# Weight rows of a deformable convolution: joined products on VectorE, row ends summed on TensorE

### What is the reference?

```python
def reference(x, ...):
    x = x + L0(gn(x)); x = x + L1(gn(x)); x = x + L2(gn(x))
    return x + L3(gn(x))

def L3(inp):                      # C = 256, G = 16 groups, 9 taps, 32 x 32 pixels
    xproj = inp @ in_w + in_b
    x1 = gelu(layer_norm(depthwise3x3(inp)))
    offset = x1 @ off_w + off_b
    mask = softmax((x1 @ mask_w + mask_b), over the 9 taps)
    # px, py: pixel + tap + offset, for every pixel, group, tap
    samp = ((v00 * (1 - wx) + v01 * wx) * (1 - wy)
            + (v10 * (1 - wx) + v11 * wx) * wy)
    return einsum('hwpc,hwp->hwc', samp, mask) @ out_w + out_b
```

### Which lines change?

Both units of a pair that lie in the same half of the image and both have the step are multiplied by one VectorE instruction of 2688 elements; the others have one of 1344. Products lie as (unit, row, tap, 64) and no longer as (tap, row, 64). TensorE adds all nine rows: rows 0 to 7 fill a bank of 512 for each half of the partitions, and row 8 of both units goes into a third bank by one 64-column matmul over all 128 partitions for each unit, with a matrix that is the identity or the identity turned by 64. VectorE's sums of ends are gone, with the semaphore that kept them. ScalarE copies eight rows (512 elements) from each of two banks and row 8 from the third, after the last matmul. There are three slots instead of two, in other buffers, blanked by GpSimd at other times. The orders of all engines are new.

```diff
 ORDER: all five strings replaced
...
-        spread = hats_spread[:, 2 * HAT:].rearrange("p (t j e a) -> p t j e a", t=2, j=3, e=E)
-        partial = sb("partial", [P, 3 * E * HG + 2 * RUNS])
+        even_products = hats_spread[:, 2 * HAT:]
+        odd_products = sb("odd_products", [P, 2 * 3 * E * HG])
...
+        def products_of(n, step):
+            cubes = even_products if (n * FIRST_STEP[TWOS] + step) % 2 == 0 else odd_products[:, :]
+            return cubes.rearrange("p (x e j a) -> p x e j a", x=2, e=E, j=3)
...
 TensorE, rows_of_weights
-                        for j, source, to in ((1, slice(0, E * HG), slice(0, E * HG)), (0, slice(HG, E * HG), slice(0, (E - 1) * HG)),
-                                              (2, slice(0, (E - 1) * HG), slice(HG, E * HG))):
+                        for j, source in ((1, slice(0, E)), (0, slice(0, E)), (2, slice(0, E - 1))):
                             for x, k in steps_of(w, step):
                                 for a in range(2):
                                     rows_in = slice(a * SIDE, (a + 1) * SIDE)
-                                    mm = pe.matmul(ps[turned(x, a), 4 + a, to], ident[rows_in, rows_in], planes[rows_in, j, source],
...
+                                    to = slice((source.start + j) * HG, (source.stop + j) * HG)
+                                    pe.matmul(ps[turned(x, a), 4 + a, to], ident[rows_in, rows_in], products[rows_in, x, source, j, :],
+                                              start=(k == 0 and j == 1), stop=(done and j == 2), skip_group_check=True)
+                        for x, k in steps_of(w, step):
+                            mm = pe.matmul(ps[:, last_row_bank[n], x * HG:(x + 1) * HG], cst_("turned" if x else "ident"), products[:, x, E - 1, 2, :],
+                                           start=(step == 0 and x == steps_of(w, 0)[0][0]), stop=done, skip_group_check=True)
                         mm.then_inc(s_read, 1)
...
 VectorE, rows_of_weights
+                    def multiply(units, o):
+                        of_y, of_x = ([f[i] for f in units] for i in range(2))
+                        apart = lambda aps: [[aps[-1].offset - aps[0].offset, len(aps)]]
+                        rows_y = bass.AP(of_y[0].tensor, of_y[0].offset, [list(of_y[0].ap[0])] + apart(of_y) + [[TAPS * HG, E], [1, 3 * HG]])
+                        same_x = bass.AP(of_x[0].tensor, of_x[0].offset, [list(of_x[0].ap[0])] + apart(of_x) + [[0, E], [1, 3 * HG]])
+                        return build(vec.tensor_tensor(o.rearrange("p x e j a -> p x e (j a)"), rows_y, same_x, ALU.mult))
...
-                        for x, k in steps_of(w, step):
-                            if k > 0:
-                                yield
-                                ve.wait_ge(s_wb, max(made[x], summed[x]))
-                                every = slice(0, P)
-                                summed[x] = build(vec.tensor_tensor(ends(cube[x], every), ends(cube[x], every), ends(last[x], every), ALU.add))
+                        if as_one(w, step):
+                            multiply([factors(2 * w + x, k) for x, k in steps_of(w, step)], products)
+                        else:
+                            for x, k in steps_of(w, step):
+                                multiply([factors(2 * w + x, k)], products[:, x:x + 1])
...
 ScalarE, rows_of_weights
-                            last = act.activation(bass.AP(o.tensor, o.offset, [list(o.ap[0]), [(D - 1) * RUN, 2]] + skew),
-                                                  bass.AP(kept.tensor, kept.offset, [list(kept.ap[0]), list(kept.ap[1]), [G, YI], [1, G]]),
-                                                  ACT.Copy)
-                    last.then_inc(s_ends, 1)
-                    yield
                     ac.wait_ge(s_read, n * FIRST_STEP[TWOS] + FIRST_STEP[w + 1])
+                    for half in range(2):
...
+                        act.activation(bass.AP(o.tensor, o.offset + (D - 1) * RUN, [list(o.ap[0]), [RUNS, 2]] + skew),
+                                       bass.AP(sums.tensor, sums.offset, [list(sums.ap[0]), [(1 - 2 * half) * HG, 2], [G, YI], [1, G]]), ACT.Copy)
                     for a in range(2):
                         o = slot[:, a, :]
-                        act.activation(bass.AP(o.tensor, o.offset + RUN, [list(o.ap[0]), [RUN, D - 2]] + skew),
-                                       bank(4 + a, (D - 2) * HG).rearrange("p (d i g) -> p d i g", d=D - 2, i=YI), ACT.Copy).then_inc(s_wrow, 1)
+                        act.activation(bass.AP(o.tensor, o.offset, [list(o.ap[0]), [RUN, D - 1]] + skew),
+                                       bank(4 + a).rearrange("p (d i g) -> p d i g", d=D - 1, i=YI), ACT.Copy).then_inc(s_wrow, 1)
```

More of the change, by code:

```diff
@@ L85, in steps_of, with as_one @@
     return [(x, step - STEPS[w] + len(TAPS_NEAR[2 * w + x])) for x in range(2) if step - STEPS[w] + len(TAPS_NEAR[2 * w + x]) >= 0]
-MULTIPLIED, MADE, SUMMED = [0] * UNITS, [], []
+def as_one(w, step):
+    return len(steps_of(w, step)) == 2 and 2 * w // D == (2 * w + 1) // D
+MULTIPLIED, MADE = [0] * UNITS, []
 _at = 0
@@ L94 @@
         for _x, _k in steps_of(_w, _step):
-            _at += 1
+            if _x == 0 or not as_one(_w, _step):
+                _at += 1
             MULTIPLIED[2 * _w + _x] = _at
         MADE[-1].append(_at)
-        _at += sum(_k > 0 for _, _k in steps_of(_w, _step))
-    SUMMED.append(_at)
+BUILT = MADE[-1][-1]
 MULTIPLIED = list(accumulate(MULTIPLIED, max))
@@ L121 @@
     "sync":
-        "s S2 W s S2 s S X S s S3 s W s W s W N s N W s W2 X W N W N X W w2 X w2 X2 n w2 n w X2 n x2 w2 x w n x5",
+        "S9 s8 W7 s N3 W2 X2 N W w2 X2 w2 X2 w2 n3 w X x2 w x w2 n x4",
     "tensor":
[3 rows of a table removed]
+        "F S f S3 s2 S s2 S s S3 s2 S s S4 s S2 s3 S4 s S s S s2 S3 s S s S s S s S s S2 s3 S2 s3 S2 s4 S4 s3 S2 s S7 s2 "
+        "S s2 S5 s2 S4 s8 P W2 P W s W2 s2 W3 s2 W s4 W12 P2 p W2 p w2 X2 w2 X w X2 w3 X w X2 w2 p X w p X w X w2 X w6 x "
+        "w2 x11",
     "vector":
[7 rows of a table removed]
[4 rows of a table added]
     "scalar":
-        "F f F S f S3 s S s3 S2 s2 S s S L s S4 s5 S7 s S2 s S3 s2 S s S2 s S2 s2 S2 s5 S H3 s2 H S H s2 W2 s2 W2 H "
-        "W H W s H W3 s H W3 H W2 h W2 h3 X W2 X w2 X2 h w2 h X w2 h X w h w3 X h X w2 h w4 x w x w l x2 l x4",
+        "F2 S2 f2 S3 s5 S3 s2 S4 s S s5 S7 s S2 s S4 s3 S4 s4 S2 s4 S H2 s2 H2 S s2 W H s2 W H2 W H2 s W2 H W h W h2 s h2 "
+        "W2 w h X2 w X2 w X2 h3 w2 h X2 w4 x2 l x2 l x4",
     "gpsimd":
-        "F f S3 s S s S5 s W S3 s4 S s5 S2 s S s P s P X w p3 x",
+        "F f S4 s2 S6 s S2 s3 S s6 S3 s W s P s P w X p3 x",
 }
@@ L161 @@
 _at = 0
-for _name, _n in (("ident", P), ("group8", P), ("mean256", P), ("code", TG), ("tap_code", TAPS), ("earlier", P), ("pixel_code", HALF), ("place", TOP), ("ones", TOP), ("group_code", G), ("floor_scale", 5), ("table_at", 3),
+for _name, _n in (("ident", P), ("turned", P), ("group8", P), ("mean256", P), ("code", TG), ("tap_code", TAPS), ("earlier", P), ("pixel_code", HALF), ("place", TOP), ("ones", TOP), ("group_code", G), ("floor_scale", 5), ("table_at", 3),
                   ("row_at", 2), ("step_scale", 2), ("step_shift", 2), ("partition", TOP), ("minus_e", E),
@@ L293, in build, with slot_of @@
         image = [buffers(n) for n in range(batches)]
[L295 to L305, removed]
+        def products_of(n, step):
+            cubes = even_products if (n * FIRST_STEP[TWOS] + step) % 2 == 0 else odd_products[:, :]
+            return cubes.rearrange("p (x e j a) -> p x e j a", x=2, e=E, j=3)
+        slots = [ap.rearrange("p (a n) -> p a n", a=2) for ap in (image[0].flat_big[:, 0:2 * RUNS], image[0].late[:, 0:2 * RUNS],
+                                                                  image[0].late[:, 2 * RUNS:4 * RUNS])]
         def set_of(at):
-            return (at + 1) % 2 if at > TWOS else int(at == TWOS)
+            return int(at >= TWOS and (at - TWOS) % 2 == 0)
+        def slot_of(at):
+            return 0 if at < TWOS else 1 + (at - TWOS) % 2
         def uses(which, at):
             return sum(set_of(i) == which for i in range(at))
-        def ends(cube, rows):
-            part = cube[rows]
-            return bass.AP(part.tensor, part.offset, [list(part.ap[0]), [(3 * E - 1) * HG, 2], [1, HG]])
+        last_row_bank = (7, 3)
         hatys = [haty, image[0].xp_qx[:, 0:HAT].rearrange("p (e m a) -> p e m a", e=E, m=TAPS)]
@@ L432, in build @@
         s_read = sem("s_products_read_by_tensor")
-        s_ends = sem("s_first_and_last_diagonals_kept")
         s_wrow = sem("s_tap_weight_row")
-        s_room = sem("s_second_slots_blanked")
+        s_room = sem("s_slots_blanked")
         s_w2 = [[sem(f"s_tap_weight_rows_in_dram_{i}_{a}") for a in range(2)] for i in range(SETS)]
@@ L446, in build @@
         N_FIRST, N_LOAD = 2, 5
-        ZEROED = 3 + 3 * batches
+        ZEROED = 2 + 3 * batches
         SET = 2 + 2 * batches + 8
@@ L568, in _ @@
```

(79 more changed lines are left out.)

9 lines of the change are left out of this document (1 added, 8 removed), and 14 rows, old and new, of the table ORDER.

### What did one profiled run look like?

One profiled execution on the slowest core, in us unless ns is written; L12 is line 12 of the kernel. 1 busy time (PEld: TensorE's weight loads), 2 busy tenths in 40 slices (PEclk: granted clock), 3 DMA queues, 4 the chain that ended last, 5 costly groups with the idle time before them and its releaser, 6 DMA issues.

```text
span 594.3 us, 9374 instructions; the slowest of 8 cores (582.7 to 594.3 us)
## 1 busy us (share of the span) xinstructions
PE 434.4 (73%) x3874; PEld 225.8 (38%) x3874; DVE 407.6 (69%) x623; ACT 246.8 (42%) x358; POOL 113.2 (19%) x67
## 2 busy tenths in 40 slices
PE   0899879765837788689489973678997859773584
PEld 0366332211302253345156431223664446342463
DVE  2301328899997795289997999999969677952010
ACT  1522432011133543347941864359738556231010
POOL 5100125466234100101010303030120010044000
PEclk9999899989879798799685995698899889997798
DMA  8999950000000000021550354957777487887761
GB/s 235 352 354 349 348 187 1 1 0 1 1 1 1 0 1 0 1 95 47 211 145 12 72 115 95 335 123 215 204 180 220 110 253 153 236 225 226 241 215 38
DMA packets 86876, 83.21 MB, mean 140 GB/s; under 512 B 59312, under 2 KB 68528, under 8 KB 86064
## 3 DMA queue, kind: packets, MB, share of 16 engines
q1 hardware_dynamic: 85152, 79.28, 45.6%
q10 hardware_dynamic: 1296, 2.75, 1.3%
q0 software_dynamic: 384, 0.56, 0.4%
HBM read 35.72 MB, written 46.86 MB: 139 GB/s over the span
## 4 chain that ended last, share of the span: by engine, by line
DVE 35%; PE 29%; ACT 13%; issue 11%; SPq 6%; DMA 4%; POOL 2%; POOLq 0%; DVEq 0%; ACTq 0%
PE ps L703 6%; PE ps L920 5%; DVE hats_spread L1494 4%; PE ps L948 3%; SPq L528 3%; DVE xp_qx L1098 3%; SPq L646 3%; PE ps L962 2%; PE ps L729 2%; DVE partial L1494 2%; DVE work L1155 2%; ACT hats_spread L1639 2%; DVE work L1177 2%; PE ps L778 2%; DVE om L1494 2%
## 5 line engine op out<-in xcount | busy, mean ns | idle before, releaser
L920 PE MATMUL ps<-hats_spread,cst 64*64 64x384 f32 (+1 forms) x504 | 65.0, 588 | 18.0 <-DVE hats_spread L1494 12.6
L778 PE MATMUL ps<-work,early_weights 64*64 64x512 f32 x288 | 44.7, 726 | 25.9 <-DVE work L1177 10.7
L920 PE MATMUL ps<-partial,cst 64*64 64x384 f32 (+1 forms) x252 | 50.0, 530 | 18.1 <-DVE big L1494 12.2
L920 PEld LDWEIGHTS ps<-hats_spread,cst 64*64 64x64 f32 x504 | 24.1, 153 | 52.4 <-issue 24.7
L1542 DVE SCALAR_TENSOR_TENSOR big<-ps,cols,big 128x256 f32<-128x256 f32 x8 | 3.5, 480 | 53.4 <-PE ps L963 53.4
L1834 ACT ACTIVATE near_samp<-ps 128x512 f32<-128x512 f32 x16 | 9.6, 598 | 71.8 <-PE ps L948 71.8
L1494 DVE TENSOR_TENSOR hats_spread<-hats_spread 128x1344 f32<-128x1344 f32 x21 | 32.3, 1552 | 5.4 <-PE ps L920 5.1
L920 PEld LDWEIGHTS ps<-partial,cst 64*64 64x64 f32 x252 | 17.2, 139 | 45.0 <-issue 19.0
L962 PE MATMUL ps<-near_samp,wout 128*128 128x256 f32 x128 | 31.1, 386 | 3.3 <-ACT near_samp L1834 3.3
L1494 DVE TENSOR_TENSOR hats_spread<-xp_qx,hats_spread 128x1344 f32<-128x1344 f32 x21 | 32.1, 1548 | 0.7 <-PE ps L920 0.6
L778 PEld LDWEIGHTS ps<-work,early_weights 64*64 64x64 f32 x288 | 9.8, 149 | 58.4 <-DVE work L1177 24.0
(11 more groups left out here) (358 smaller groups left out, 992.5 us busy)
## 6 DMA issues: line engine op xcount, KB each, us to landing
taps_dram<-hats_spread SPq DMA_DIRECT2D x13, 1152.0 KB, 18.9
band<-taps_dram SPq DMA_DIRECT2D x44, 288.0 KB
taps_dram<-partial SPq DMA_DIRECT2D x52, 192.0 KB, 3.3
taps_dram<-om SPq DMA_DIRECT2D x20, 192.0 KB, 4.3
img_dram<-hats_spread SPq DMA_DIRECT2D x2, 1344.0 KB, 26.6
wdw<-img_dram SPq DMA_DIRECT2D x18, 128.0 KB, 3.9
work<-taps_dram SPq DMA_DIRECT2D x8, 288.0 KB
band<-taps_dram SPq DMA_DIRECT2D x22, 96.0 KB
```

The source lines that it names most:

```text
L778: mm = pe.matmul(ps[g * SIDE:(g + 1) * SIDE, 4 + 2 * (i % 2) + h - 4 * f, :], w2x[rows_in, i // TAPS, i % TAPS, g * SIDE:(g + 1) * SIDE], ...
L920: mm = pe.matmul(ps[turned(x, a), 4 + a, to], ident[rows_in, rows_in], planes[rows_in, j, source], start=(k == 0 and j == 1), stop=(step = ...
```

### What were the times without the change?

| | |
|---|---|
| median of 3 runs | 597.32 us (595.54 to 610.7) |
| the profiled execution: time / span of its slowest core | 596.25 us / 594.3 us |
| VectorE (DVE) busy | 407.6 us, 69% |
| TensorE (PE) matmul busy | 434.4 us, 73% |
| ScalarE (ACT) busy | 246.8 us, 42% |
| GpSimd (POOL) busy | 113.2 us, 19% |
| chain that ended last | DVE 35%, PE 29%, ACT 13% |

### What was predicted before the run?

VectorE, nearly never idle from about 300 to 523 us, was taken as the bound. Image 0's rows give back 8 us, image 1's perhaps 3 of 8, some 2 lost: 9 us, so 588 us, 8 times in 10 between 577 and 599.

### Did it help?

Change in run time: +4.4%.

The changed kernel takes 623.66 us (median of 6 runs, 618.2 to 626.31) against 596.66 us before: a ratio of 1.0439, 95% interval 1.0402 to 1.0476, slower by 4.4%. Forecast were 588 us and at most 599. In some executions the cores of one die run at a lower granted clock and take some per cent longer; times here are medians of all executions, and ratios compare only those without it.

What follows compares the result with a forecast made beforehand.

Steps and rivals of the forecast that it cites:

- VectorE's saving: Both images' weight rows: 48 sums of row ends (13.5 us) gone and products joined; VectorE does some 17 us less.
- TensorE's addition: Weight-row steps on TensorE: 64 more columns and ninth-row matmuls cost 0.4 to 0.5 us per step, about 21 us over 46.
- image 0's rows give back all of their 8 us: Image 0's rows, 300 to 400 us: TensorE, with 6 us in 20 to spare, takes the added work; 8 us gained.
- the way by which the forecast saw 603 us: TensorE's added 21 us lands where far points and sampling share it, and copies delay each pair's store: 603 us.
- Joining the products: VectorE's weight-row products: 36 instructions go by joining two in one, at about 0.15 us fixed cost each; 5 us at most.
- The new order may give or cost a few: Step order of the changed kernel: may give or cost a few us beside the 588 us forecast.

### Why was the prediction wrong?

The forecast was 588 us, faster; measured were 623.7 us, 4.4% slower. Main cause: image 0's sampling starts 33 us later behind the first weight row, 148.5 us instead of 115.1 (medians of the cores), and from there to the end the two kernels take 171.7 and 177.0 us, so this start carries all of the loss. Two things make it late. The pairs are paced by TensorE and ScalarE, no longer by VectorE, so that the first eight gain nothing (113.3 us after, 113.4 before). And behind the eighth pair, where sampling used to start at once, it now waits 35 us: 22 until the ninth pair's copies (10 before) and 13 for two steps of image 1. The largest part that one edit removes is the ninth row: without its matmuls and copies the kernel is 11 us faster (1.0202 against 1.0392 of the kernel before, on one chip, with the blanking moved; on another chip, without that, 1.0142, and the stretch before sampling 12 us shorter).

1. VectorE's saving, forecast as 17 us, was over-sized. The durations of the products and the sums of ends did fall from 143.7 us on one core to 125.0: 48 sums of 0.28 us are gone and a joined product takes 2.95 us instead of twice 1.55. But durations of neighbouring instructions overlap by some 0.08 us: the start behind a joined product comes 2.87 us after its own, the start behind two single ones 2.94 us, so joining saves 0.07 us and not 0.15. Busy time on core 0 fell from 407.9 us to 399.7 in the changed kernel with GpSimd's blanking moved away, 8 us; without that it was 406.8, since three small instructions took 10 us where they take under 1 us undisturbed.

2. TensorE's addition, forecast as 0.4 to 0.5 us a step, was mis-sized: 2.38 us of quarter matmuls and 0.60 us for the ninth row, against 2.27 us before, so 0.7 us a step and 32 us in all. The step before had been taken as 1.8 us.

3. The step that failed is "image 0's rows give back all of their 8 us", because TensorE had 6 of 20 us to spare. Idle time was read as room. The chain of one pair of three steps shows what is in it: TensorE's step, ScalarE's copies (two of 0.39 us that are new, two of 1.0 us) while TensorE must wait, a step of 4.07 us at the low clock after that wait, then the product that needs the freed buffer: 13.75 us, in which VectorE is busy for 11.4, 9 of them with the three products. The first eight pairs took 113.3 us. With the ninth row's copies left out they took 106.9 us, with its matmuls left out too 105.6, so that the 8 us are there once the ninth row is not, and the chain there was VectorE's again.

4. That TensorE's load lands hardest where it shares itself with sampling, the way by which the forecast saw 603 us, was made likely, not shown, and is too small for what was measured. The same number of matmuls of 64 columns added to the kernel before lengthened the cores' median span by 5 us in one execution; beside a trace from another chip it was 2 us longer before sampling and 6 us behind it.

5. The start of sampling was not in the sum. In the kernel before, sampling begins behind the eighth of nine pairs. The ninth row of image 0 lies in a bank of the sampling, so it must now wait for the ninth pair, and the order puts two steps of image 1 ahead as well. The wait for the ninth pair alone, put into the kernel before, lengthened that stretch by 8 us and the kernel by 0.66% (0.36 to 0.96%), 4 us.

6. Joining the products was taken as a gain of up to 5 us. With the products apart again the kernel was at 1.0247 of the kernel before, below the changed kernel's 1.0439, and the stretch before sampling 5 us shorter. Part of that may be how the waits happen to fall.

7. "The new order may give or cost a few" is open. With the old order, adapted, the changed kernel was at 1.1086, so the new one is better than that. But it puts far-point matmuls ahead of the ninth pair: on core 0 TensorE is idle for 16.4 us while the ninth pair's first product lies ready. Ten of these us are the three small instructions; an order without the rest was not tried.

The costs were measured one at a time and overlap; they don't add up exactly. Without the ninth row 1.4 to 2.0% of loss remain. Late sampling may be all of it, but that is not shown: 8 us of delay cost the kernel before 4 us, and without the ninth row sampling still starts 22 to 25 us later than in the kernel before, for a loss of 8 to 12 us. The two image 1 steps that the order puts ahead of sampling, 13 us between the ninth pair's copies and the first sampling matmul, were not moved in any run.

### What carries over to other kernels?

An engine's idle time is not room if the idle time is a wait in a loop of engines: write down the loop for one unit of work (matmuls, copies out of the bank, first step at the low clock, next product) and compare its length with the bottleneck's busy time before moving work into it. Before work is given a bank or a buffer, ask which later stage starts in it, and count the delay of that start. Count what an instruction costs by the distance to the next start and not by its duration. When an operation is moved to another place in time, look at what small instructions of other engines it will lie beside.

### What did the runs show of the hardware?

GpSimd's MEMSETs hold VectorE's TENSOR_SCALARs: of 2 and 16 elements they took 3.45, 3.42 and 3.10 us beside MEMSETs of 2.7 and 6.2 us, and 0.17, 0.49 and 0.23 us with the MEMSETs moved away. On core 0 they end at 404.60, 409.68 and 412.81 us, and MEMSETs end at 404.57, 409.65 and 412.78 us. TENSOR_TENSORs are not held: in the kernel before, the same MEMSET of 6.21 us (from 384.22 us) lies over products of the usual 1.55 us.

```profile
384.22 6.21 POOL L1964 MEMSET band<- 32x3584 f32 x2 [13.91 <-DMA om_dram<-band]
```

```profile
388.66 1.56 DVE L1494 TENSOR_TENSOR partial<-xp_qx,hats_spread 128x1344 f32<-128x1344 f32 x1
```

The Trainium skill, SBUF — State Buffer, section "Who interferes with whom", states that a tensor_scalar in a 2-port mode and GpSimd exclude each other for a whole instruction, while a VectorE instruction with two SBUF inputs is only in the way of a GpSimd instruction that reads SBUF; both halves agree with these rows, though no row shows the mode.

A matmul of 64 columns over all 128 partitions is dear: two of them, for the two units of a step, take 0.60 us, a quarter of the 2.38 us that the step's twelve quarter matmuls of 384 to 448 columns (24 rows of the trace) take, overlapping on different quarters.
